# Moving an affine from ScalarE to GpSimd and VectorE in a two-layer convolution and feed-forward kernel

### Which function is being tuned?

```python
xn = layernorm(x, ln_attn_g, ln_attn_b)             # over D = 128 * 64 = 8192
x = x + (sigmoid(xn @ Wr) * scan(k * v)) @ Wo       # k = xn @ Wk, v = xn @ Wv
x = x + gelu(conv_freq(layernorm(x, ln_freq_g, ln_freq_b)) + freq_b)       # gives x2
to = conv_time(layernorm(x, ln_time_g, ln_time_b)) + time_b               # depthwise, 3 taps
x = x + layernorm(to, time_ln_g, time_ln_b)         # gives x3; b is time_ln_b, g is time_ln_g
mid = gelu(x @ ffn_W1 + ffn_b1)                     # 64 -> 256
x = x + (mid @ ffn_W2 + ffn_b2)                     # 256 -> 64, gives x4
```

### Which lines change?

ScalarE's affine of the feed-forward is gone. GpSimd adds b to x2 in place, a group at a time: groups 0, 1 and 2 after centring groups 3, 5 and 7 of the time convolution, group 3 right behind, groups 4 to 7 once it has computed the rstd of the layer norm behind the time convolution. VectorE forms x3 = z * g + (x2 + b) with one scalar_tensor_tensor a chunk, in place of one add a group. The order of VectorE's first steps in the feed-forward changes, and z_used counts two phases a tile instead of three.

```diff
+                def add_bias(s):
+                    xg = xt[:, GC * s:GC * (s + 1), 1:T + 1]
+                    bias = vec[:, B4, GC * s:GC * (s + 1)].unsqueeze(2).to_broadcast([P, GC, T])
+                    nc.gpsimd.tensor_tensor(xg, xg, bias, ALU.add).then_inc(biased_done, 1)
+
                 def centre_for_time(it):
...
                         nc.gpsimd.tensor_tensor(z[:, s % 3, :, :], xt[:, GC * s:GC * (s + 1), 1:T + 1], mean,
                                                 ALU.subtract).then_inc(centred_done, 1)
+                        if s in (3, 5, 7):
+                            add_bias(s // 2 - 1)
+                    add_bias(3)
...
                         if ln == 0:
                             centre_for_time(layer * TILES + n)
+                        if ln == 1:
+                            for s in range(4, NG):
+                                add_bias(s)
...
-                    for s in range(NG + 2):
-                        if s < 2:
-                            affine(lambda i: z[:, s % 2, i, :], it, 2, s, vec[:, G4], vec[:, B4])
-                        if s >= 2:
-                            for u in range(4 * (s - 2), 4 * (s - 1)):
-                                act.wait_ge(up_done, it * NU + (u + 1))
-
-                                if u >= 4:
-                                    act.wait_ge(down_done, it * NU + (u - 3))
-                                nc.scalar.activation(mid[:, u % 4], pf[:, u % 2], ACT.Gelu_apprx_tanh,
-                                                     bias=cols[:, 1 + u % 2:2 + u % 2]).then_inc(mid_done, 1)
-                                if u % 2 == 0 and s < NG:
-                                    affine(lambda i: z[:, s % 2, i, :], it, 2, s, vec[:, G4], vec[:, B4],
-                                           part=(u // 2 % 2 * HC, (u // 2 % 2 + 1) * HC))
-                        if s == 4:
+                    for u in range(NU):
+                        act.wait_ge(up_done, it * NU + (u + 1))
+
+                        if u >= 4:
+                            act.wait_ge(down_done, it * NU + (u - 3))
+                        nc.scalar.activation(mid[:, u % 4], pf[:, u % 2], ACT.Gelu_apprx_tanh,
+                                             bias=cols[:, 1 + u % 2:2 + u % 2]).then_inc(mid_done, 1)
+                        if u == 11:
                             gate(layer * (TILES + 1) + n + 1)
...
                         i0, i1 = (half * HC, (half + 1) * HC) if s == 0 else (0, GC)
-                        dve.wait_ge(z_used, (it * 3 + 2) * ZS + (half + 1 if s == 0 else s + 2))
-                        xg = x[:, GC * s + i0:GC * s + i1, 1:T + 1]
-                        v.tensor_tensor(xg, xg, z[:, s % 2, i0:i1], ALU.add).then_inc(x3_done, 1)
-
-                    normalise_first(to, 1, ln + 1)
-                    centred = centre(to, 1 + GC, 1, 0, GC, rows)
+                        dve.wait_ge(z_ready, (it * 3 + 2) * ZS + (half + 1 if s == 0 else s + 2))
+                        if half == 0:
+                            dve.wait_ge(biased_done, it * NG + (s + 1))
+                        for i in range(i0, i1):
+                            c = GC * s + i
+                            last = v.scalar_tensor_tensor(
+                                out=x[:, c, 1:T + 1], in0=z[:, s % 2, i, :], scalar=vec[:, G4, c:c + 1],
+                                in1=x[:, c, 1:T + 1], op0=ALU.mult, op1=ALU.add)
+                        last.then_inc(x3_done, 1)
+
+                    dve.wait_ge(rows_done, ln + 2)
+                    bank_rows = pg[:, 2 * T:4 * T]
+                    scale(centre(to, 1, 0, 0, HC, bank_rows), 0, 0, HC, bank_rows)
                     add_time_conv(0, 0)
-                    scale(centred, 1, 0, GC, rows)
+                    link(v.tensor_copy(rows[:, :], bank_rows))
+                    scale(centre(to, 1 + HC, 0, HC, GC, rows), 0, HC, GC, rows)
                     add_time_conv(0, 1)
+                    scale(centre(to, 1 + GC, 1, 0, GC, rows), 1, 0, GC, rows)
```

More of the change, by code:

```diff
@@ L150, in build @@
         centred_done = sem("centred_done")
+        biased_done = sem("biased_done")
         x3_done = sem("x3_done")
@@ L287, in centre_for_time @@
                             pool.wait_ge(z_ready, (it * 3 + 1) * ZS + 2)
-                            pool.wait_ge(z_used, it * 3 * ZS + ZS)
+                            pool.wait_ge(z_used, it * 2 * ZS + ZS)
                         if s >= 3:
@@ L544, in zs @@
                     def zs(phase, s):
-                        return (it * 3 + phase) * ZS + (s + 2)
+                        return (it * 2 + phase) * ZS + (s + 2)
                     def centre(src, c, s, i0, i1, r):
@@ L779, in tile @@
                             if 0 <= j < NH:
-                                pe.wait_ge(z_used, it * (3 * ZS) + min(HC * (j + 1) // GC + 2, ZS))
+                                pe.wait_ge(z_used, it * (2 * ZS) + min(HC * (j + 1) // GC + 2, ZS))
                                 if j >= 2:
```

### What does the profiler show before the change?

The page is one execution under the profiler, slowest core; times in us unless marked ns, Lnnn a source line. Parts: engine busy times, 40 slices in busy tenths (PEclk is TensorE's granted clock), DMA queues, the critical chain, the costliest instruction groups (busy, mean ns, idle before and its releaser), DMA issues.

```text
span 6567.1 us, 132361 instructions
## 1 busy us (share of the span) xinstructions
PE 5687.3 (87%) x49916; PEld 3182.1 (48%) x49916; DVE 4315.7 (66%) x7639; ACT 4446.9 (68%) x10040; POOL 697.8 (11%) x375
## 2 busy tenths in 40 slices
PE   7888888888898888898888888898888888888988
PEld 5445444545444555444464545444455444454444
DVE  3667666676667676666647676667676666766676
ACT  2776667776767776667727776767766677767676
POOL 0111100111101111101101111101111001111011
PEclk9999999999999999999999999999999999999999
DMA  4221222211222212222232212222212222112221
GB/s 134 78 59 51 60 72 71 78 52 52 66 66 77 69 48 61 63 72 78 85 89 77 70 48 64 60 71 78 61 51 61 69 72 78 52 53 65 69 74 40
DMA packets 306991, 442.40 MB, mean 67 GB/s; under 512 B 8352, under 2 KB 271008, under 8 KB 271264
## 3 DMA queue, kind: packets, MB, share of 16 engines
q1 hardware_dynamic: 306336, 433.62, 22.9%
HBM read 299.38 MB, written 134.22 MB: 66 GB/s over the span
## 4 chain that ended last, share of the span: by engine, by line
issue 80%; ACT 10%; DVE 5%; POOL 3%; PE 1%; POOLq 0%; DVEq 0%; ACTq 0%
ACT to L314 6%; ACT pf L354 4%; POOL z L292 2%; DVE z L606 2%; DVE to L617 1%; POOL stat L278 1%; DVE z L551 1%; DVE to L613 1%; PE py L834 0%; PE pf L824 0%; DVE z L558 0%; PE pg L706 0%; DVE rows L570 0%; ACT rows_b L357 0%; DVE diag L457 0%
## 5 line engine op out<-in xcount | busy, mean ns | idle before, releaser
L369 ACT ACTIVATE mid<-pf,cols 128x1024 f32<-128x1024 f32 x1024 | 1119.0, 1106 | 331.8 <-PE pf L824 314.6
L314 ACT ACTIVATE to<-z,vec 128x128 f32<-128x128 f32 x2048 | 816.9, 482 | 775.7 <-DVE z L558 775.7
L314 ACT ACTIVATE to<-z,tap 128x128 f32<-128x128 f32 x2048 | 987.1, 482 | 258.4 <-DVE z L558 203.2
L824 PE MATMUL pf<-xt,w_up 64*128 64x512 f32 x4096 | 1091.2, 627 | 77.1 <-ACT mid L369 77.1
L314 ACT ACTIVATE z<-z,vec 128x128 f32<-128x128 f32 x2048 | 836.6, 483 | 370.8 <-DVE z L558 366.4
L834 PE MATMUL py<-mid,w_down 128*64 128x512 f32 x4096 | 1001.6, 610 | 0.0
L696 PE MATMUL pa<-xa,w_proj 128*128 128x128 f32 x4352 | 948.0, 301 | 15.6 <-issue 9.8
L697 PE MATMUL pa<-xa,w_proj 128*128 128x128 f32 x4352 | 890.5, 288 | 0.0
L681 PE MATMUL pg<-to 128*64 128x65 f32 x4096 | 366.1, 256 | 507.4 <-DVE to L617 507.0
L785 PE MATMUL pf<-to,w_main 128*128 128x512 f32 x1024 | 588.8, 657 | 216.2 <-ACT mid L346 135.2
L696 PEld LDWEIGHTS pa<-xa,w_proj 128*128 128x128 f32 x4352 | 715.8, 205 | 79.6 <-issue 41.1
(11 more groups left out here) (120 smaller groups left out, 8339.9 us busy)
## 6 DMA issues: line engine op xcount, KB each, us to landing
xa<-x_dram SPq DMA_DIRECT2D x68, 1024.0 KB, 6.3
xa<-x_mid_dram SPq DMA_DIRECT2D x68, 1024.0 KB, 6.2
xt<-x_dram SPq DMA_DIRECT2D x64, 1024.0 KB, 6.3
x_mid_dram<-xt SPq DMA_DIRECT2D x64, 1024.0 KB, 5.1
xt<-x_mid_dram SPq DMA_DIRECT2D x64, 1024.0 KB, 6.3
out_dram<-xt SPq DMA_DIRECT2D x64, 1024.0 KB, 5.1
w_proj<-w_proj_dram SPq DMA_DIRECT2D x8, 2072.0 KB, 14.6
w_out<-w_out_dram SPq DMA_DIRECT2D x2, 2048.0 KB, 11.6
```

Of the source, the lines that this page charges most:

```text
L314: last = nc.scalar.activation(dst(i), z[:, s % 2 if slot is None else slot, i, :], ACT.Identity, bias=bias[:, c:c + 1], scale=scale[:, c:c ...
L369: nc.scalar.activation(mid[:, u % 4], pf[:, u % 2], ACT.Gelu_apprx_tanh, bias=cols[:, 1 + u % 2:2 + u % 2]).then_inc(mid_done, 1)
L824: last = mm(pf[:, u % 2, par, :], w_up[own, k * P:(k + 1) * P], xt[own, HC * j:HC * (j + 1), 1:T + 1], start=True, stop=True)
```

### How fast was the old version?

| | before |
|---|---|
| median of 3 runs | 6573.41 us (6569.29 to 6575.0) |
| profiled execution, its time and span | 6569.18 us, 6567.1 us |
| mean granted TensorE clock | 0.952 |
| TensorE busy | 5687.3 us (87%) |
| VectorE busy | 4315.7 us (66%) |
| ScalarE busy | 4446.9 us (68%) |
| GpSimd busy | 697.8 us (11%) |
| affine of the feed-forward (ScalarE, z from z and vec, x2048) | 836.6 us busy, 483 ns each |
| GELU of the feed-forward (ScalarE, x1024) | 1119.0 us busy, 1106 ns each |
| centring on GpSimd (x224) | 623.3 us busy, 2788 ns each |

### What was predicted before the run?

TensorE was taken to bound most of the feed-forward. Costs of 5.1 + 0.5 less a gain of 1 made 4.6 us a tile, 147 us over 32 tiles, shaded to 120 us: 6695 us, 8 in 10 between 6590 and 6790.

### Did it help?

Change in run time: +2.9%.

| | before | after |
|---|---|---|
| median | 6571.35 us (6562.41 to 6575.0, 4 runs) | 6763.16 us (6758.38 to 6764.25, 4 runs) |
| ratio to before, 95% interval | | 1.0293 (1.0275 to 1.031), slower |
| profiled execution, its time and span | 6569.18 us, 6567.1 us | 6763.94 us, 6762.1 us |
| mean granted TensorE clock | 0.952 | 0.933 |
| VectorE busy | 4315.7 us | 4969.5 us |

What follows compares the result with a forecast made beforehand.

Steps and rivals of the forecast that it cites:

- the main mechanism: Time convolution and feed-forward: GpSimd and VectorE seem to exclude each other where both read two SBUF tensors.
- The time convolution: Four new GpSimd adds among VectorE's scalar_tensor_tensor operations: about 1.3 us each, 5.1 us a tile.
- VectorE's slack a group: Time convolution: only 0.87 us a group, taken off each add's undisturbed 2.15 us.
- The start of the feed-forward: Four GpSimd adds fall where VectorE makes the first x3; charged 0.5 us a tile.
- The gain from ScalarE's relief: Feed-forward: 64 affines taken from ScalarE give back TensorE idle time and waits; 1 us a tile kept.
- the cap of 3 us: Feed-forward: at most some 3 us a tile, from 2.41 us of TensorE idle and about 1 us of waits.
- the shading of it to 120 us: Whole kernel: the 147 us loss lowered to 120 us, since some adds will find gaps.
- The way to the other side: Adds slip wholly into VectorE's gaps, 2 us a tile of TensorE idle returns: 6510 us; faster given 0.16.

### Why was the prediction right, and what in it was mis-sized?

The kernel was forecast to become slower, 6695 us with a range of 6590 to 6790 us. It took 6763 us against 6571 us. The direction and the main mechanism, adds on GpSimd that hold up VectorE, held. Two terms of the sum were too small, a cost and a gain, so that part of their errors cancelled, and the third came out right partly by luck.

**The main cause.** While GpSimd adds b, VectorE is held out of operations that read two tensors of SBUF, and also out of one that reads a single tensor there (the diagonal, below). With the adds taken out the changed kernel took 6493 us instead of 6763 us; with the adds alone put into the kernel before, it took 6777 us instead of 6571 us. In the changed kernel's timeline a VectorE operation of 16 elements, 0.18 us in the kernel before, took 1.70 us and ended with the add beside it, and the eight scalar_tensor_tensor operations that add a tap of the time convolution took 5.51 us instead of 2.17 us beside two adds. Operations that read one of their tensors from PSUM kept their 1.22 and 0.69 us. The Trainium skill, page "SBUF — State Buffer", section "Who interferes with whom", states it as a rule: a VectorE instruction with two SBUF inputs contends with a GpSimd instruction that reads SBUF, because the second input comes through the read interface that they share. The trace agrees for these two-input operations, with the 1.70 and 5.51 us above.

The other explanation, that VectorE's eight small operations in place of one add are the cost and the adds are free, would leave 6763 us when the adds are taken out; it took 6493 us. Nor is it the wait for an add to be finished: VectorE shows no such wait, its operations themselves last longer.

**The time convolution: right in size, in part by luck.** The forecast was 1.3 us for each of four adds, their undisturbed length less VectorE's slack a group, 5.1 us a tile. Measured were 5.06 us a tile in the trace, and 154 us (4.8 us a tile) as the difference to a kernel without these four adds. The slack is where it was said to be: VectorE's waits for ScalarE's tap, 235.4 us in all before, fell to 116.0 us, and only what went beyond them lengthened the stage. But the length that went into the sum was not the one measured. An add is shorter than assumed, 1.89 us instead of 2.15 us, and the four held VectorE for 6.56 us in the tile read, 1.64 us each. What made up for it was not in the forecast: once VectorE is late, its operation of 16 elements falls four times a tile under GpSimd's centring, which was there before, and loses 2.3 us more. Both together lengthened VectorE's busy time in the stage by 8.60 us, 2.15 us an add, the figure assumed.

**The start of the feed-forward: too small.** The forecast charged 0.5 us a tile for the four adds there. With and without these four the kernel took 6609 and 6493 us, 3.6 us a tile. What was sized too small is what the adds do to the first x3: its first four operations took 3.97 us instead of 1.14 us, 2.83 us more. The diagonal that VectorE writes for the broadcast of mean and rstd, an operation with one SBUF tensor and a scalar from a column, was shut out as well, 1.91 us instead of 0.29 us; but VectorE has to wait for the broadcast anyway, and only 0.5 us of this delays what follows.

The delay was then not absorbed: VectorE was so nearly full (in the changed kernel busy 15.19 of 16.00 us in the stretch below) that it carried its lateness on. TensorE's waits for x3 and for the residual were 110.8 us in the run of the changed kernel and 30.1 us in that of the changed kernel without the adds: 2.5 us a tile of the 3.6. In one tile of the changed kernel they are 1.70 us for a later group of x3, then 1.05 and 0.93 us for residuals; one residual wait of about 0.9 us is there without the adds too. The row gives the stretch and its length, then the busy time of TensorE, its weight loads, VectorE, ScalarE and GpSimd, the granted clock, and the DMA share and GB/s.

```profile
1674.00:1690.00 16.00, 12.89 (x66) 4.39 (x62) 15.19 (x38) 8.43 (x8) 0.55 (x1) 1.00 0.25 67
```

**The gain from ScalarE's relief: too small too.** The forecast kept 1 us of at most 3 us a tile: TensorE's idle time at the start of the stage and about 1 us of waits behind it. The changed kernel without the adds was 78 us faster than the kernel before, 2.4 us a tile. VectorE's eight small operations took back 55 us (with a plain add in their place and no adds it took 6438 us), of which 30 us are one wait for a residual. The waits behind the start were there, although TensorE showed as busy 7.80 of 7.80 us: in the kernel before, every second row of up projections took 2.22 us instead of 1.99 us, five times in the tile read, 1.2 us. The kernel with the small operations stayed under the cap of 3 us; the one without went over it, 133 us, 4.1 us a tile. That one also leaves out g and b and keeps the new order of VectorE's first steps, so not all of it need be ScalarE's relief.

**The sum.** Measured a tile: 4.8 + 3.6 - 2.4 = 6.0 us, the whole change; it adds up because each term is the difference between two of the kernels. The forecast's own sum was 4.6 us a tile, 147 us, and the shading of it to 120 us, on the ground that some adds would find gaps, took it further off the 192 us. The cost at the start of the feed-forward was 3.1 us too low and the gain 1.4 us too low, so that nearly half of the first error was made good by the second; that the time lies in the range is owed to this: with the gain as small as forecast and all else as measured, it would have been about 6763 + 32 x 1.4 = 6808 us, an estimate, above the range. Some adds did find gaps: the four at the start of the feed-forward, 7.51 us long, held VectorE for 4.45 us, and the rest ran while it waited for the broadcast or read PSUM. The four in the time convolution, 7.57 us long, held it for 6.56 us.

**The way to the other side** was said to be 6510 us, if the adds cost nothing. With the adds out it took 6493 us: that estimate was good, its condition was not met.

### What carries over to other kernels?

Work moved to an idle GpSimd was not free here, where it reads SBUF: look at the timeline of VectorE under the GpSimd operations that exist already, and as an estimate charge each new one with its full length less VectorE's slack there. Count every VectorE operation in reach that reads two SBUF tensors, and the small ones on the way to a broadcast too. Ask also what VectorE will meet once it is late: here it ran into GpSimd's old operations too. And where an engine is nearly full, as VectorE was here with 15.19 of 16.00 us, expect a delay at the start of a stage to come back at later waits.

### What did the runs show of the hardware that was not expected?

- A tensor_scalar of 128 x 128 float32 on VectorE, one SBUF tensor and a scalar from a column, was held up by GpSimd's add like the two-tensor operations: 1.91 or 1.92 us instead of 0.29 us in each of the three kernels that have the adds at the start of the feed-forward. A copy from PSUM to SBUF of 128 x 256 elements beside the adds kept its 0.42 us (in the kernel before with the adds put in).
- Which engine waits is not always the same. In the changed kernel GpSimd's four adds back to back took 7.51 us, 1.88 us each, while VectorE was kept waiting; single ones took 1.89 us. With the adds put into the kernel before, the four took 7.91 us, so that GpSimd lost a little too. Its centring operations, which start just behind the start of VectorE's scaling, took 3.03 us against 2.15 us: there GpSimd was the one that waited.
- A GpSimd operation of 128 x 1024 took 1.89 us with the broadcast of one value a chunk as second input (an add in place), and 2.15 us with the broadcast row of 128 values (a subtraction into another buffer). Which of these differences makes it was not tested.
